# The second bias of the first expert layer, added by a one-row product in each slot

## The edit

The gates matrix, its five VectorE operations, the products L1373 and L1379, the copies L700 and the additions L1045 go. In each slot of the first mixture a third product is added to the two of "down": a row of 128 ones (one partition) times the row of `b2` of that slot's expert, accumulated in the same bank. The biases are loaded into one partition, by a transfer that stands behind that of `w2`. The first addition of the combination reads the token from `xmoe` where it read the sum in `xagg`.

```diff
-        b2 = sb("b2", [E, D])
+        ones_row = sb("ones_row", [1, P])
+        b2 = region[0:1, E * F // 4:E * F // 4 + E * D].rearrange("p (e d) -> p e d", e=E)
...
             sp.dma_start(w2_0, L0_ffn_w2.rearrange("e (h p) d -> p e h d", p=P)).then_inc(down_w_in[0], 16)
+            sp.dma_start(b2, L0_ffn_b2.unsqueeze(0)).then_inc(down_w_in[0], 16)
...
-            for g in range(NG):
-                act.wait_ge(gates_turned, g + 1)
-                if g >= 2:
-                    act.wait_ge(bias_done, g - 1)
-                nc.scalar.copy(wide[0:E, g % 2, :], bank[4 + g % 2][0:E, :]).then_inc(gatesT_ready, 1)
...
-                                                      scalar=wrow[:, k, t:t + 1], in1=acc[:, t, :],
+                                                      scalar=wrow[:, k, t:t + 1], in1=(base if k == 0 else acc)[:, t, 0:D],
...
-            for k in range(K):
-                run(V.tensor_tensor(gates_k, iota_e[:, :].unsqueeze(1).to_broadcast([P, NT, E]),
-                                    chosen[:, k, :].unsqueeze(2).to_broadcast([P, NT, E]), ALU.is_equal))
-                if k == 0:
-                    run(V.tensor_tensor(gates, gates_k, wk[:, k, :].unsqueeze(2).to_broadcast([P, NT, E]), ALU.mult))
-                else:
-                    run(V.tensor_tensor(gates_k, gates_k, wk[:, k, :].unsqueeze(2).to_broadcast([P, NT, E]), ALU.mult))
-                    V.tensor_tensor(gates, gates, gates_k, ALU.add).then_inc(gates_ready, 1)
-            dve.wait_ge(gates_ready, 1)
             plan_slots(0)
-            for g in range(NG):
-                dve.wait_ge(bias_done, g + 1)
-                V.tensor_tensor(xagg[:, g * GT:(g + 1) * GT, :], bank[g][:, :].rearrange("p (t d) -> p t d", t=GT),
-                                xmoe[:, g * GT:(g + 1) * GT, 0:D], ALU.add).then_inc(bias_used, 1)
...
                                             w_down[:, bass.ds(experts[0], 1), f, :],
-                                            start=(f == 0), stop=(f == FH - 1))
+                                            start=(f == 0), stop=(l == 1 and f == FH - 1))
+                        if l == 0:
+                            last = T.matmul(bank[6 + b][:, 0:D], ones_row[:], b2[:, bass.ds(experts[0], 1), :],
+                                            start=False, stop=True)
                         last.then_inc(down_done[l], 1)
...
                 pe.wait_ge(slots_known[l], 1)
-                if l == 0:
-                    pe.wait_ge(bias_used, NG)
-                pe.wait_ge(down_w_in[l], 16)
+                pe.wait_ge(down_w_in[l], 16 * (2 if l == 0 else 1))
...
-            for g in range(NG + 1):
-                if g < NG:
-                    ...
-                    for b in range(GT):
-                        last = T.matmul(bank[4 + g % 2][0:E, b * P:(b + 1) * P], gates[:, g * GT + b, :], ident[:],
-                                        start=True, stop=True)
-                    last.then_inc(gates_turned, 1)
-                if g >= 1:
-                    pe.wait_ge(gatesT_ready, g)
-                    for b in range(GT):
-                        last = T.matmul(bank[g - 1][:, b * P:(b + 1) * P],
-                                        wide[0:E, (g - 1) % 2, b * P:(b + 1) * P], b2[:], start=True, stop=True)
-                    last.then_inc(bias_done, 1)
             slots(0)
```

More of the change, by code:

```diff
@@ L205, in gnn_moe_gnn_moe_kernel @@
         row_f = scratch[:, 256:256 + SLOTS]
-        gates = xnT[1][:, 0:NT * E].rearrange("p (t e) -> p t e", t=NT)
-        gates_k = tmpB[:, 0:NT * E].rearrange("p (t e) -> p t e", t=NT)
         bank = [ctx.enter_context(nc.psum_tensor(f"bank{n}", [P, 512], f32)) for n in range(8)]
@@ L258, in gnn_moe_gnn_moe_kernel @@
         filled = pair("filled")
[L259 to L263, removed]
         squared = sem("squared")
@@ L303, in gnn_moe_gnn_moe_kernel @@
                 "down_done", "out_ready", "dest", "may_send", "row_out")]
-        SMALL_LOADS = 13
+        SMALL_LOADS = 12
         block = ctx.enter_context(nc.Block())
@@ L383, in _ @@
                 (gamma[:], L0_ffn_gamma.partition_broadcast(P)), (beta[:], L0_ffn_beta.partition_broadcast(P)),
-                (b2[:], L0_ffn_b2),
             ]:
@@ L472, in _ @@
                 G.memset(ident[:], 1.0), G.memset(ones[:], 1.0), G.memset(segment[:], 1.0),
-                G.memset(fill_rows[:], 0.0), G.memset(neg_half[:], -0.5), G.memset(not_before[:], -1.0),
+                G.memset(fill_rows[:], 0.0), G.memset(neg_half[:], -0.5), G.memset(ones_row[:], 1.0), G.memset(not_before[:], -1.0),
                 G.memset(slot_expert[:], 0), G.memset(slot_row[:], 0),
@@ L1008, in square_piece, with combine @@
                                        op1=ALU.mult).then_inc(squared, 1)
-            def combine(l, g, acc):
+            def combine(l, g, base, acc):
                 dve.wait_ge(tok_in[l][g], 16)
@@ L1135, in _ @@
             for g in range(NG):
-                combine(0, g, xagg)
+                combine(0, g, xmoe, xagg)
                 layer_stats(xagg, g * GT, mix_stats)
@@ L1175, in _ @@
             for g in range(NG):
-                combine(1, g, xres)
+                combine(1, g, xres, xres)
         @block.tensor
@@ L1352, in one_more @@
                         last = T.matmul(bank[6][:, 0:D], hidT[:, 0, f * P:(f + 1) * P],
-                                        w_down[:, bass.ds(expert, 1), f, :], start=(f == 0), stop=(f == FH - 1))
+                                        w_down[:, bass.ds(expert, 1), f, :],
+                                        start=(f == 0), stop=(l == 1 and f == FH - 1))
+                    if l == 0:
+                        last = T.matmul(bank[6][:, 0:D], ones_row[:], b2[:, bass.ds(expert, 1), :],
+                                        start=False, stop=True)
                     last.then_inc(x_down_done, 1)
@@ L1366, in _ @@
                 (17, to_token_major, 2), (20, count_ranks, 0), (21, turn_tokens, 1), (22, gate_logits, 1)])
-            for g in range(NG + 1):
-                if g < NG:
-                    pe.wait_ge(gates_ready, 1)
-                    if g >= 2:
-                        pe.wait_ge(gatesT_ready, g - 1)
-                    for b in range(GT):
-                        last = T.matmul(bank[4 + g % 2][0:E, b * P:(b + 1) * P], gates[:, g * GT + b, :], ident[:],
-                                        start=True, stop=True)
-                    last.then_inc(gates_turned, 1)
-                if g >= 1:
-                    pe.wait_ge(gatesT_ready, g)
-                    for b in range(GT):
-                        last = T.matmul(bank[g - 1][:, b * P:(b + 1) * P],
-                                        wide[0:E, (g - 1) % 2, b * P:(b + 1) * P], b2[:], start=True, stop=True)
-                    last.then_inc(bias_done, 1)
             slots(0)
```

## What the kernel has to compute

```python
gate_logits = x @ gate_w + gate_b
topk_vals, topk_idx = jax.lax.top_k(gate_logits, 2)
topk_w = softmax(topk_vals, axis=-1)
h = relu(einsum('bsh,ehf->bsef', x, w1) + b1)
expert_out = einsum('bsef,efh->bseh', h, w2) + b2
sel = take_along_axis(expert_out, topk_idx[:, :, :, None], axis=2)
moe = sum(topk_w[..., None] * sel, axis=2)
y = x + moe
return layernorm(y) * gamma + beta
```

## The kernel as it stood

| what | value |
|---|---|
| time, median of three executions | 476.1 us |
| span of the profiled execution | 474.5 us |
| TensorE matmul busy | 326.1 us (69%) |
| VectorE busy | 285.9 us (60%) |
| GpSimd busy | 203.7 us (43%) |
| ScalarE busy | 187.6 us (40%) |
| products L1373, of the gates and the identity | 7.4 us |
| products L1379, of the turned gates and the biases | 7.9 us |

### Profiler output for the unedited kernel

How to read it: one execution, slowest core, us unless ns; L and a number is a source line. 1 busy time by engine, 2 the same in 40 slices (tenths; PEclk the granted TensorE clock), 3 DMA queues, 4 the chain that set the end, 5 groups by cost and what they waited for, 6 DMA issues and landing times. The chain is left out here.

```text
span 474.5 us, 7879 instructions
## 1 busy us (share of the span) xinstructions
PE 326.1 (69%) x1751; PEld 235.9 (50%) x1752; DVE 285.9 (60%) x1028; ACT 187.6 (40%) x397; POOL 203.7 (43%) x313
## 2 busy tenths in 40 slices
PE   3666999999654887776720499999840088888910
PEld 2544555565343676565620245444440088888910
DVE  1999785247778467767778880007778134444507
ACT  3779374154321056767762412212420123333400
POOL 2022020100777846777852430000577536766830
PEclk9989899999955578989975589999955579999965
DMA  8697440320114444555405046000173656766635
GB/s 290 262 370 272 167 178 0 111 68 1 46 51 118 102 126 134 155 145 143 121 17 176 0 161 194 0 1 0 38 223 107 168 154 214 228 223 221 202 94 188
DMA packets 50591, 64.91 MB, mean 137 GB/s; under 512 B 7332, under 2 KB 38481, under 8 KB 48512
## 3 DMA queue, kind: packets, MB, share of 16 engines
q1 hardware_dynamic: 33728, 39.57, 26.9%
q10 hardware_dynamic: 12096, 16.52, 10.6%
q0 software_dynamic: 4736, 8.47, 5.7%
HBM read 41.89 MB, written 12.94 MB: 116 GB/s over the span
## 5 line engine op out<-in xcount | busy, mean ns | idle before, releaser
L1187 PE MATMUL bank<-adjT,xagg 128*128 128x512 f32 x256 | 122.5, 607 | 2.3 <-DVE xagg L843 2.0
L505 POOL DMA_INDIRECT dispatched<-xmoe,pos x64 | 63.8, 997 | 101.9 <-DVE pos L932 83.6
L532 POOL DMA_INDIRECT expert_out<-slot_out,dest x84 | 85.6, 1019 | 19.2 <-issue 9.9
L1187 PEld LDWEIGHTS bank<-adjT,xagg 128*128 128x128 f32 x256 | 45.5, 194 | 39.7 <-issue 39.3
L1200 PE MATMUL bank<-ident,region 128*128 128x128 f32 x256 | 39.9, 303 | 20.3 <-DVE adjT L860 9.9
L1200 PEld LDWEIGHTS bank<-ident,region 128*128 128x128 f32 x256 | 34.1, 157 | 38.0 <-issue 28.2
L1321 PE MATMUL bank<-slotT,adjT 128*128 128x128 f32 x336 | 46.1, 282 | 0.0
L1310 PE MATMUL bank<-region,hbuf 128*128 x168 | 30.8, 309 | 18.5 <-ACT hbuf L726 14.6
L1321 PEld LDWEIGHTS bank<-slotT,adjT 128*128 128x128 f32 x336 | 42.6, 199 | 0.0
L1329 PE MATMUL bank<-ident,slot_in 128*128 128x128 f32 x84 | 24.4, 293 | 25.8 <-DMA slot_in<-dispatched 22.8
L1159 DVE TENSOR_TENSOR hbuf<-adjT,bank 128x256 f32<-128x256 f32 x42 | 17.7, 421 | 38.9 <-ACT adjT L783 36.9
(11 more groups left out here) (167 smaller groups left out, 484.8 us busy)
## 6 DMA issues: line engine op xcount, KB each, us to landing
region<-in_adj_dram SPq DMA_DIRECT2D x16, 1024.0 KB, 6.4
adjT<-region ACTq DMA_DIRECT2D x42, 256.0 KB
slot_in<-dispatched SPq DMA_DIRECT2D x84, 65.0 KB
region<-in_L_ffn_w_dram ACTq DMA_DIRECT2D x42, 128.0 KB, 2.1
region<-in_L_ffn_w_dram SPq DMA_DIRECT2D x2, 2048.0 KB, 11.1
dispatched<-fill_rows SPq DMA_DIRECT2D x32, 65.0 KB, 3.5
region<-expert_out SPq DMA_DIRECT2D x4, 512.0 KB, 5.6
adjT<-expert_out SPq DMA_DIRECT2D x4, 512.0 KB, 5.6
```

Of the source, the lines that this page charges most:

```text
L505: G.indirect_dma_start(out=dispatched, out_offset=bass.IndirectOffsetOnAxis(ap=pos[:, k, t:t + 1], axis=0), in_=xmoe[:, t, :], in_offset=N ...
L532: G.indirect_dma_start(out=expert_out, out_offset=bass.IndirectOffsetOnAxis(ap=dest[:, h:h + 1], axis=0), in_=slot_out[:, h, :], in_offset ...
L1187: return [lambda j=j: T.matmul(bank[g][:], xagg[:, j, :], adjT[:, j, g * GW:(g + 1) * GW], start=(j == first), stop=(j == last)) for j in ...
```

## On the chip

The edit cost 9.8% of the run time.

The kernel takes 522.16 us (median of four executions, 521.71 to 523.03) where the kernel before takes 475.88 us (median of four, 475.62 to 477.2). The ratio is 1.0976, with a 95% interval of 1.0953 to 1.1000: 46 us slower. The profiled execution has a span of 521.2 us, against 474.5.

The account below looks back on a forecast made before the run. The prediction took a cycle through VectorE, ScalarE and TensorE to bound the loop. From 476.1 us it subtracted 2.2 for the earlier start and added 3.3 for the new product: 477.2 us, 8 times in 10 between 474.0 and 480.2.

Parts of the forecast that it names:

- The start: At the start of the slots, TensorE's first transpose comes at about 165.0 us instead of 167.27, gaining some 2.2 us.
- The step that failed: In the slots' loop, the new product takes about 0.27 us, costing 0.09 us a step, 3.3 us over 37 steps.
- a cycle of VectorE, ScalarE and TensorE: In the loop, square, tanh, relus, "down", "up", transpose and copy set the pace: 4.00 us for three steps, 1.33 each.
- a third of TensorE's extra time: In the loop, the cycle spans three steps, so the product's 0.27 us in TensorE's link costs 0.09 us a step.
- The range: Whole kernel: 8 times in 10 between 474.0 and 480.2 us; slower by over 0.3% had chance 0.42.
- a colder clock in the first steps: In the loop's first steps, TensorE's colder clock may add a little; no size was given.
- the address of the biases: In the loop, the biases' address may add a little time; no size was given.

## Review

### Why the prediction was wrong

**The start.** I expected the slots, the 42 blocks of 128 rows through which the first expert layer's loop works, to begin when the first rows land, some 2.2 us earlier, and that whole gain to reach the end. The first half was right in kind: TensorE's first transpose of a slot follows 2.07 us behind the request for the rows in place of 4.77 (2.70 us gained; I had put 2.5 us for the 2.07, without a row to show it). The request, which I had held fixed, came 1.58 us earlier in the trace, but the trace is already 1.07 us ahead some 20 us before the slots, in a product that stands ahead of the work that was taken out. The second half is not borne out: with no product of the biases at all the slots began 3.87 us earlier in the trace, and their last "down", the second product of an expert layer, only 1.18 us earlier. The kernel took 0.9937 of the time before in that form (0.9911 to 0.9962), a gain of 2 to 4 us.

**The step that failed** is the price of the new product in the slots' loop: "a product is two records, so the new one takes about 0.27 us. It costs a third of that a step, 0.09 us", or 3.3 us in all. That took the one-row product for a product like its neighbours, and the granted clock of the kernel before for given. Measured, the slots grew by 50.6 us, from about 73.4 to 124.0.

**The main cause** is that the product over a single row holds TensorE at 1.2 GHz through all 42 slots: the granted clock is 0.50 over the slots, where it was 0.93 before, and a step takes 2.94 us where it took 1.33. With the same product made over 128 rows, 127 of them with weights of zero, the clock over the slots is 0.94 and the kernel takes 476.9 us, 0.9987 of the time before (0.9949 to 1.0024). All else is as in the slow kernel, the count of products and the 21 us of idle TensorE ahead of the slots included. That 476.9 us lies near the 477.2 us that I had predicted is no proof of the terms behind them: with 128 rows the slots took 76.7 us, 3.3 us more than before, but without any product they took 76.1 us.

Two things add up in it. At 1.2 GHz the one-row form costs 0.59 us a step more than the form with 128 rows, and the rows show where most of it lies: TensorE does not load the weights of the one-row product, nor those of the next, ahead of time. The weight load stands still for 0.22 to 0.23 us ahead of each and starts together with its product, where with 128 rows it starts 0.21 us earlier. The page "TensorE: Matmul & The Clock Gate" of the Trainium skill states, under "Why this matters for your kernels", that a single matmul over 32 rows takes as long as one over 128. That is said of a single product, and no run here has 32 rows; in this loop, where products of different row counts follow each other, the trace does not bear it out for 1 and 64 rows. From the one-row product to the next it was 0.72 us, with 128 rows 0.42 us, and 64 rows cost what one row costs. The larger part is the clock: with TensorE at work on full-row products up to the slots, a step with the one-row product took 1.61 us at 2.4 GHz, and 2.94 us once the clock had fallen.

**Why the clock stays down** could be narrowed. With 64 rows in place of one, the products start at the same distances to 0.02 us, so the stops are the same, and yet the clock rose after one step from the cold start of the slots, and after two steps behind a pause of 6.3 us that had made it fall; so the rows at work count. With 128 rows, and TensorE made to wait for its own products ahead of the new one and behind it, a step took 3.30 us and the clock stayed at 0.50 for 145 us; so the stops count too. With 128 rows and the wait behind only, at 2.93 us a step, it rose. And it is the rise that fails: once at 2.4 GHz, after full-row products up to the slots, the clock held through one-row slots for 27 us. A wait of 2.17 us at a turn of the loop left it up, a later one of 2.03 us did not, and from there on it stayed at 0.50. The same page of the Trainium skill says in its Part 1, "The HAM clock gate", that sustained activity of TensorE releases its throttle. Read by busy time, the trace disagrees: TensorE was busy for 123.84 of 124.01 us and was not released. How the chip weighs rows and stops against each other stays open.

**The pace of the loop.** I took a cycle of VectorE, ScalarE and TensorE for the limit, and a third of TensorE's extra time for the cost. That described the kernel before. In the changed kernel TensorE alone sets the pace: it is busy for 123.84 of 124.01 us, ScalarE and VectorE wait for it, and the cycle has no say.

**The range.** The ways that I weighed on the slow side were a colder clock in the first steps and the address of the biases, which "may add a little". The trace before showed that TensorE came into the slots cold; I did not ask what in the new loop could keep it so.

### What to carry to other kernels

When a product over few rows goes into a loop of full products, price it by what it does to its neighbours' weight loads, and look at the granted clock after the change: a TensorE that is 100% busy may be busy because it is slow. Padding with rows of zero weights cost nothing in columns here and was worth 45 us (522.16 against 476.9); the memory behind those rows only has to hold finite values. And where TensorE enters a loop cold, or falls back at one of its turns, as here, ask what could hinder the rise: here a step with the one-row product took 1.61 us with the clock up and 2.94 us with it down.

### What the runs showed of the hardware

- Rows whose weights are all zero counted as rows at work: with one row of ones and 63 of zeros the clock rose from 0.50 to 1.00 within two steps, with the row of ones alone it stayed at 0.50 for 124 us.
- The stops between products of different row counts were the same for 64 rows as for one: they add 0.59 us a step at 1.2 GHz. A one-row product of 4 columns in 16-bit floats, ahead of the product over 128 rows, still cost 0.41 us a step there.
- The time of the weight load itself hardly depended on the rows: for the product over one row its median was 308 ns, for the same product over 128 rows, with TensorE waiting ahead of it and behind it, 311 ns, both at 1.2 GHz. That agrees with the section on LDWEIGHTS in "TensorE: Matmul & The Clock Gate" of the Trainium skill, by which the rows do not change that time.
